# A two-layer graph network: sums on their way to the output, and adds to the output by larger rows

### Which function is being tuned?

```python
edge_index = stack([src, dst])
h = maximum(layernorm(x), 0)
x = x + attention(h, Wq, Wk, Wv, edge_index)   # 4 heads; per edge q.k, clip, exp; sums over rows = src
h = maximum(layernorm(x), 0)
x = x + sage(h, edge_index)
# attention: att = exp(clip(q.k)); out = segment_sum(att / (segment_sum(att)[rows] + 1e-8) * v, rows)
# sage:      conv(h) = segment_mean(h[src], dst) @ Wl + b + h @ Wr;  conv2(relu(conv1(h)))
```

### What was edited?

- `sums` on their way to `out` get twelve places in place of four (`last_sums`: the four `sums` and two halves of each of the four `got` buffers).
- Units are halves of whole 16-row chunks. Kept units are 48 in place of 49, late units 26 in place of 25, and both are added two at a time: 37 adds of 128 rows of 4 KB in place of 74 of 2 KB. The kept adds are spread between the late ones. x1 is loaded 4 units ahead in place of 8.
- Both key loads are cut so that 112 rows go apart from the rest; dst goes through ScalarE's queue.
- The sage stage's norm on edges subtracts the mean on VectorE (`centre`) and ScalarE applies ReLU with a scale only; `shift_e` falls away, and `x1_e` has one buffer, the centred values two.

```diff
-KEPT = ROUNDS
-LAST = UNITS + 1 - DIRECT - KEPT
+UNITS = 2 * (FULL + 1)
+KEPT = ROUNDS - 1
+LAST = UNITS - DIRECT - KEPT
 NX = 12
-X_AHEAD = 8
+X_AHEAD = 4
...
+        last_sums = [t[:, 0:TILES * D] for t in sums] + [t[:, n * TILES * D:(n + 1) * TILES * D] for t in got for n in range(2)]
+        NS = len(last_sums)
...
+            flat = src_key[:].rearrange("p a b -> p (a b)")
+            sp.wait_ge(s_fill, 1)
+            for a, z in ((0, WHOLE), (WHOLE, P - 1)):
+                sp.dma_start(flat[a:z, :], src[a * COLS:z * COLS].rearrange("(p c) -> p c", c=COLS)).then_inc(s_keys, 16)
...
-                        sp.wait_ge(last_out[s % NX], 16 * ((s - NX - DIRECT - KEPT) // NX + 1))
+                        sp.wait_ge(last_out[s % NX // 2], 16 * ((s - NX - DIRECT - KEPT) // NX + 1))
...
             def scatter_out(i):
                 scatter(OUT + i, out, lambda j: dst_row[:, i, j:j + 1],
-                        sums[(OUT + i) % NB][:, 0:TILES * D].rearrange("p (t d) -> p t d", d=D))
+                        last_sums[i % NS].rearrange("p (t d) -> p t d", d=D))
...
-            out8 = out.rearrange("(n r) w -> n (r w)", r=R8)
-
-            def add(u, of, s):
-                pool.indirect_dma_start(out=out8, out_offset=bass.IndirectOffsetOnAxis(ap=unit_row[:, u:u + 1], axis=0),
+            out16 = out.rearrange("(n r) w -> n (r w)", r=ROWS)
+
+            def add(c, of, s):
+                pool.indirect_dma_start(out=out16, out_offset=bass.IndirectOffsetOnAxis(ap=chunk_row[:, c:c + 1], axis=0),
                                         in_=of, in_offset=None, compute_op=ALU.add).then_inc(s, 16)
...
-            for f in range(LAST):
-                s = DIRECT + KEPT + f
-                pool.wait_ge(y_read, s + 1)
+            pool.wait_ge(y_read, DIRECT + KEPT)
+            kept = 0
+            for f in range(LAST // 2):
+                for t in range(kept, KEPT // 2 * f // (LAST // 2 - 1)):
+                    add(DIRECT // 2 + t, slots[:, 2 * t:2 * t + 2, :].rearrange("p t w -> p (t w)"), kept_out)
+                    kept = t + 1
+                s = DIRECT + KEPT + 2 * f
+                pool.wait_ge(y_read, s + 2)
                 after_waits()
-                add(s, xa[s % NX].rearrange("p r d -> p (r d)"), last_out[s % NX])
-                for t in range(2 * f, min(2 * f + 2, KEPT)):
-                    add(DIRECT + t, slots[:, t, :], kept_out)
+                n = s % NX
+                add(s // 2, area[:, n * HALF:(n + 2) * HALF], last_out[n // 2])
...
+            def centre(of, to, n):
+                return V.scalar_tensor_tensor(out=to, in0=bcast(mean2[:, 0:n], D), scalar=-0.5, in1=of, op0=ALU.mult, op1=ALU.add)
...
-                deviations(x1_e[i % 2][:], TILES, True)
+                deviations(x1_e[:], TILES)
...
+                centre(x1_e[:], x_mid[i % 2], TILES).then_inc(xm_ready, 1)
                 compare(b)
-                dve.wait_ge(rstd_ready, b + 1)
-                V.scalar_tensor_tensor(out=shift_e[:], in0=mean2[:, 0:TILES].unsqueeze(1).broadcast_to([P, 2, TILES]), scalar=0.5,
-                                       in1=rstd[:, 0:2 * TILES].rearrange("p (a t) -> p a t", a=2),
-                                       op0=ALU.mult, op1=ALU.mult).then_inc(shift_e_ready, 1)
...
+            def copy_last_sums(i):
+                act.wait_ge(sum_done, OUT + i + 1)
+                if i >= NS:
+                    act.wait_ge(scattered, 64 * (OUT + i - NS + 1))
+                A.copy(last_sums[i % NS], LAST_SUMS[:, 0:TILES * D]).then_inc(sums_ready, 1)
+
+            last = E - (P - 1) * COLS
+            flat = dst_key[:].rearrange("p a b -> p (a b)")
+            act.wait_ge(s_fill, 2)
+            for a, z in ((0, WHOLE), (WHOLE, P - 1)):
+                A.dma_start(flat[a:z, :], dst[a * COLS:z * COLS].rearrange("(p c) -> p c", c=COLS)).then_inc(s_keys, 16)
...
-                    ins = A.activation(h_e[i % 2][:, j, :], x1_e[i % 2][:, j, :], ACT.Relu, bias=shift_e[:, 1, j:j + 1],
-                                       scale=rstd[:, TILES + j:TILES + j + 1])
+                    ins = A.activation(h_e[i % 2][:, j, :], x_mid[i % 2][:, j, :], ACT.Relu, scale=rstd[:, TILES + j:TILES + j + 1])
...
-                    copy_sums(OUT + e - 2, LAST_SUMS, D)
+                    copy_last_sums(e - 2)
```

More of the change, by code:

```diff
@@ L13 @@
 PAD_KEY = N + TILES * P
+WHOLE = P - 16
 TABLE = -(-(PAD_KEY + 1) // (ROUNDS * P // 4)) * (ROUNDS * P // 4)
@@ L21 @@
 TAIL = (N - FULL * CHUNK) // ROWS
+TAIL_WHOLE = TAIL // 16 * 16
+PAST = (FULL + 1) * CHUNK
 NB = 4
@@ L27 @@
 ZA = TABLE * D // (ROUNDS * P)
-assert COLS == ROUNDS * TILES and FULL + 1 == ROUNDS and FULL * CHUNK + TAIL * ROWS == N
+assert COLS == ROUNDS * TILES and FULL + 1 == ROUNDS and FULL * CHUNK + TAIL * ROWS == N and (FULL + 1) * CHUNK <= TABLE
 assert TABLE * W % (ROUNDS * P) == 0 == TABLE * D % (ROUNDS * P)
@@ L43 @@
 R8 = 8
-UNIT = P * R8
-UNITS = N // UNIT
-UTAIL = (N - UNITS * UNIT) // R8
+UNITS = 2 * (FULL + 1)
 DIRECT = 24
-KEPT = ROUNDS
-LAST = UNITS + 1 - DIRECT - KEPT
+KEPT = ROUNDS - 1
+LAST = UNITS - DIRECT - KEPT
 NX = 12
-X_AHEAD = 8
+X_AHEAD = 4
 AHEAD = 30
 EDGE_FROM = DIRECT - 3
-assert UNITS * UNIT + UTAIL * R8 == N
+assert DIRECT % 2 == KEPT % 2 == LAST % 2 == NX % 2 == 0
 def pieces(j):
@@ L85, in gnn_kernel @@
         agg_sums = nc.dram_tensor("agg_sums", [TABLE, D], fp32).ap()
-        x1_dram = nc.dram_tensor("x1_dram", [N, D], fp32).ap()
+        x1_dram = nc.dram_tensor("x1_dram", [TABLE, D], fp32).ap()
         key_dram = nc.dram_tensor("key_dram", [2 * COLS, P], fp32).ap()
@@ L93, in gnn_kernel @@
         zeros = work[:, :]
+        mid = work[:, 0:R8 * D].rearrange("p (r d) -> p r d", d=D)
         eps = sb("eps", [P, 1])
@@ L118, in gnn_kernel @@
         lane = sb("lane", [P, 2])
-        unit_row = sb("unit_row", [P, UNITS + 1], i32)
+        chunk_row = sb("chunk_row", [P, FULL + 1], i32)
         cnt = sb("cnt", [P, ROUNDS, TILES])
@@ L181, in gnn_kernel @@
         shift = sb("shift", [P, R8])
-        shift_e = sb("shift_e", [P, 2, TILES])
         both_r = two(sb, "both_r", [P, TILES])
@@ L192, in gnn_kernel @@
         gT = two(sb, "gT", [P, 4 * P])
-        h_pair = gT[1][:].rearrange("p (j e d) -> p j e d", e=2, d=D)
+        h_mid, h_pair = (t[:].rearrange("p (j e d) -> p j e d", e=2, d=D) for t in gT)
+        x_mid = [t[:, :, 0, :] for t in (h_mid, h_pair)]
         hT = catT[0]
@@ L200, in gnn_kernel @@
         z_inv = sb("z_inv", [P, TILES, HEADS])
-        x1_e = [sb("x1_e", [P, TILES, D]), q_sb]
+        x1_e = sb("x1_e", [P, TILES, D])
         h_e = two(sb, "h_e", [P, TILES, D])
@@ L246, in gnn_kernel @@
         vals_ready, kept_x, kept_h = sem("vals_ready"), sem("kept_x"), sem("kept_h")
-        shift_e_ready, he_ready = sem("shift_e_ready"), sem("h_edge_ready")
+        xm_ready, he_ready = sem("x_centred"), sem("h_edge_ready")
         loaded = [sem(f"chunk_loaded{n}") for n in range(NB)]
@@ L256, in gnn_kernel @@
         kept_out = sem("kept_added")
-        last_out = [sem(f"last_added{n}") for n in range(NX)]
+        last_out = [sem(f"last_added{n}") for n in range(NX // 2)]
         def chunk_of(t):
@@ L261, in chunk_of, with all_chunks_of @@
                 t[FULL * CHUNK:N, :].rearrange("(p r) w -> p (r w)", r=ROWS)
+        def all_chunks_of(t):
+            return t[0:(FULL + 1) * CHUNK, :].rearrange("(c p r) w -> c p (r w)", p=P, r=ROWS)
         def unit_of(t, u):
[L264 to L269, removed]
+            return all_chunks_of(t)[u // 2][:, u % 2 * R8 * D:(u % 2 + 1) * R8 * D]
         def bcast(col, inner):
@@ L295, in key_row_of @@
             return flat.rearrange("(a n) -> a n", a=1).broadcast_to([P, TILES * P])
-        ALL = DIRECT + KEPT + LAST
+        ALL = UNITS
         SAGE, OUT = ROUNDS, 2 * ROUNDS
@@ L304, in _ @@
             last = E - (P - 1) * COLS
[L305 to L310, removed]
+            flat = src_key[:].rearrange("p a b -> p (a b)")
+            sp.wait_ge(s_fill, 1)
+            for a, z in ((0, WHOLE), (WHOLE, P - 1)):
+                sp.dma_start(flat[a:z, :], src[a * COLS:z * COLS].rearrange("(p c) -> p c", c=COLS)).then_inc(s_keys, 16)
+            sp.dma_start(flat[P - 1:P, 0:last], src[(P - 1) * COLS:E].rearrange("(p c) -> p c", p=1)).then_inc(s_keys, 16)
             sp.wait_ge(s_fill, 3)
@@ L337, in load_lo_row @@
                 sp.dma_start(lo_row[r % 2], row.broadcast_to([P, w])).then_inc(lo_row_in[r % 2], 16)
-            sp.dma_start(out[N:TABLE, :].rearrange("(p r) w -> p (r w)", p=P), zeros[:, 0:(TABLE - N) * D // P]).then_inc(s_out, 16)
+            sp.dma_start(out[PAST:TABLE, :].rearrange("(p r) w -> p (r w)", r=ROWS - 2), zeros[0:(TABLE - PAST) // (ROWS - 2), 0:(ROWS - 2) * D]).then_inc(s_out, 16)
             sp.wait_ge(s_b2all, 1)
@@ L346, in _, with flat @@
                     load_lo_row(c - FIND_FROM + 1)
-                for u in range(begun, min(DIRECT + (UNITS + 1 - DIRECT) * (c + 1) // ROUNDS, UNITS + 1)):
```

(76 more changed lines are left out.)

### What does the profiler show before the change?

The page is one execution under the profiler, slowest core; times in us unless marked ns, Lnnn a source line. Parts: engine busy times, 40 slices in busy tenths (PEclk is TensorE's granted clock), DMA queues, the critical chain, the costliest instruction groups (busy, mean ns, idle before and its releaser), DMA issues. The chain is left out here.

```text
span 2377.7 us, 29913 instructions
## 1 busy us (share of the span) xinstructions
PE 1450.4 (61%) x8164; PEld 1124.5 (47%) x8164; DVE 1166.5 (49%) x5383; ACT 1082.2 (46%) x2993; POOL 1853.1 (78%) x1462
## 2 busy tenths in 40 slices
PE   2466666666666653333333333349998899888884
PEld 1344454444444442332323233236787777776563
DVE  4365545565665645555554555524543433443441
ACT  3457552222222212222222222249976666666993
POOL 6778877777777776888888888867778878776787
PEclk9778777888898875555555555569999999999997
DMA  8944444444444446756656566456655555555799
GB/s 296 342 96 107 93 93 95 99 112 98 105 106 98 106 103 161 199 151 156 169 154 170 148 164 157 101 110 182 169 112 100 92 94 100 95 94 90 127 233 146
DMA packets 312686, 322.33 MB, mean 136 GB/s; under 512 B 210908, under 2 KB 215266, under 8 KB 312520
## 3 DMA queue, kind: packets, MB, share of 16 engines
q1 hardware_dynamic: 177560, 229.28, 29.4%
q0 software_dynamic: 120416, 65.25, 25.1%
q10 hardware_dynamic: 14544, 25.90, 3.5%
HBM read 175.46 MB, written 144.82 MB: 135 GB/s over the span
## 5 line engine op out<-in xcount | busy, mean ns | idle before, releaser
L965 PE MATMUL bank<-h_e,same 128*128 128x64 f32 x1960 | 345.7, 354 | 445.1 <-ACT h_e L907 443.4
L965 PEld LDWEIGHTS bank<-h_e,same 128*128 128x128 f32 x1960 | 332.3, 266 | 454.4 <-ACT h_e L907 452.6
L452 POOL DMA_INDIRECT got<-in_x,x_rows x352 | 341.3, 970 | 116.3 <-issue 100.6
L463 POOL DMA_INDIRECT agg_sums<-sums,dst_row x196 | 337.6, 1722 | 78.7 <-issue 59.2
L463 POOL DMA_INDIRECT out<-sums,dst_row x196 | 311.3, 1588 | 90.2 <-issue 89.6
L463 POOL DMA_INDIRECT att_sums<-sums,sum_row x196 | 313.9, 1601 | 68.7 <-issue 58.3
L1062 PE MATMUL bank<-catT,w 128*128 128x512 f32 x490 | 267.0, 628 | 55.4 <-ACT catT L927 53.1
L939 ACT ACTIVATE area<-area,shift,rstd 128x64 f32<-128x64 f32 x784 | 269.3, 429 | 0.5 <-DVE shift L776 0.5
L1075 PEld LDWEIGHTS bank<-w2r,gT 128*128 128x128 f32 x1568 | 209.6, 196 | 91.9 <-issue 69.5
L452 POOL DMA_INDIRECT got<-att_sums,src_key x196 | 201.5, 1028 | 62.1 <-issue 54.9
L839 ACT COPY sums<-bank 128x256 f32<-128x256 f32 (+1 forms) x147 | 55.4, 377 | 422.5 <-PE bank L965 320.3
(11 more groups left out here) (137 smaller groups left out, 2771.0 us busy)
## 6 DMA issues: line engine op xcount, KB each, us to landing
att_sums<-work SPq DMA_DIRECT2D x49, 552.5 KB
area<-att_sums SPq DMA_DIRECT2D x48, 544.0 KB, 5.3
agg_sums<-work SPq DMA_DIRECT2D x49, 520.0 KB, 2.9
key_row<-key_dram ACTq DMA_DIRECT2D x98, 256.0 KB, 4.8
area<-x_dram SPq DMA_DIRECT2D x97, 256.0 KB, 4.4
area<-agg_sums SPq DMA_DIRECT2D x97, 256.0 KB, 4.9
area<-in_x SPq DMA_DIRECT2D x48, 512.0 KB, 4.1
x_dram<-area SPq DMA_DIRECT2D x48, 512.0 KB, 2.8
```

Source lines behind the costliest of these rows:

```text
L452: pool.indirect_dma_start(out=to, out_offset=None, in_=table, in_offset=bass.IndirectOffsetOnAxis(ap=row, axis=0)).then_inc(s, 16)
L463: pool.indirect_dma_start(out=table, out_offset=bass.IndirectOffsetOnAxis(ap=row_of(j), axis=0), in_=values[:, j, :], in_offset=None, comp ...
L965: ins = T.matmul(to[:, i * width:(i + 1) * width], same[b % 2][:, pieces(j) + i * P:pieces(j) + (i + 1) * P], values[:, j, :], start=(j == ...
```

### How fast was the old version?

| what | us |
|---|---|
| time, median of 3 runs (lowest to highest) | 2374.13 (2372.23 to 2375.22) |
| the profiled execution's own time / its span | 2379.48 / 2377.7 |
| first gather on GpSimd (keys had landed by 12.66) | 14.23 |
| 960 to 1490 us (sage stage): GpSimd busy; its transfers | 433.71; 315, with some 0.3 idle before each |
| issue of scatters to `out`, first to last | 1730.6 to 2229.2 |
| outputs of late units on VectorE, first to last | 2210.4 to 2343.6 (25 of them) |
| issue of adds, last | 2368.7 |
| 2260 to 2320 us: ScalarE busy; TensorE busy; GpSimd busy | 54.30; 51.58; 50.24 |
| whole run, GpSimd's DMA queue: packets, MB, share of 16 engines | 120416, 65.25, 25.1% |

### What was predicted before the run?

The prediction took GpSimd's queue of indirect transfers to bound the last stage. About 100 us instead of 144 us after the scatters, some 38 us less, and about 5 us from the keys gave 2333 us, range 2310 to 2360.

### Did it help?

Run time stayed within half a per cent, down by 0.38%.

The changed kernel takes 2362.02 us (median of 17 runs, 2355.84 to 2371.42) against 2371.90 us for the kernel before (17 runs, 2363.38 to 2385.98). The ratio is 0.9962, with a 95% interval of 0.9947 to 0.9976: about 10 us faster, where 38 to 41 had been forecast. The profiled execution took 2359.83 us and spans 2358.0 us.

The account below looks back on a forecast made before the run.

Parts of the forecast that it names:

- After the scatters the kernel is bound by the issue of 74 adds, 137 us: Last stage: GpSimd issues 74 adds of 1.86 us each, 137 us, only after the scatters end at about 2231 us.
- Issue goes by rows, so 37 adds take 69 us in place of 137: Adds on GpSimd's queue: issue time depends on rows, not bytes, so 37 adds at 1.86 us take 69 us.
- The rival that the forecast named: Adds: a 4 KB row costs two issues and packets, still 137 us, plus late units' stall; about 2385 us; slower 0.05.
- A 4 KB packet takes some 310 ns, the adds 93 us of the engines: Transfers of the adds become the limit: 37 x 8 packets of 4 KB at 0.31 us, 93 us.
- Fourteen late units are left, 90 us with refill and landing: After the scatters: fourteen late units at about 5 us of ScalarE, 70 us, plus some 20 us refill and landing.
- The sum itself: Time after the scatters: about 100 us instead of 144 us, entered as some 38 us less; forecast time 2333 us.
- Twelve places only let late units come earlier; the scatters end where they did: Twelve places remove most of ScalarE's 96.5 us of waiting, off the chain; twelve late units fill the ring before scatters end.
- Keys in two queues give 5 us: Start: the first gather (14.2 us) comes about 5 us sooner, and the GpSimd-bound attention stage passes that on.
- Centring is worth nothing: Sage stage: no gain, since 315 transfers fill 528 of 530 us of GpSimd's queue.

### Why was the prediction wrong, and where it held?

**The main cause: with half the adds, issue no longer set the time after the scatters, but the next limit lay at 143.6 us and not at the forecast 100. It is the late units, whose x1 loads share the DMA engines with the adds.** Call the time from the issue of the last scatter to the end the tail. The forecast was 2333 us (2310 to 2360) from a tail of about 100 us; the time is 2362.0 us, 0.9962 of before (0.9947 to 0.9976), and the tail in the trace went from 148.5 to 143.6 us. Six kernels:

| the changed kernel with | adds in the tail | bytes added, MB | tail, us | median time, us |
|---|---|---|---|---|
| nothing else | 37 | 19.4 | 143.6 | 2362.0 |
| 74 adds by 2 KB rows | 74 | 19.4 | 149.0 | 2362.4 |
| ready late pairs ahead of all kept adds | 37 | 19.4 | 143.4 | 2360.3 |
| four places for sums | 37 | 19.4 | 141.8 | 2353.2 |
| kept adds of half the bytes | 37 | 13.1 | 124.7 | 2340.7 |
| no kept adds | 13 | 6.8 | 114.0 | 2329.4 |

(19.4 MB is 74 x 128 rows of 2 KB; the other rows are counted likewise. The last two kernels leave kept units out of the output.) With the same 37 adds, neither their order nor the places move the tail, and fewer bytes shorten it. The second row has another limit: there GpSimd issued its 74 adds back to back to the end, 27.5 us past the last late output. In the changed kernel GpSimd instead waited 64.1 us for late units.

Point by point:

- *After the scatters the kernel is bound by the issue of 74 adds, 137 us.* Right: before the change GpSimd waited 1.5 us for late units in that stretch, and with 2 KB rows put back issue sets the tail again.
- *Issue goes by rows, so 37 adds take 69 us in place of 137.* Right: 1,554 ns an add, whatever the row. But it bought nothing measurable: with the adds by 2 KB rows the kernel took 2362.4 us, as with 4 KB, since the next limit lay close behind. The rival that the forecast named, two issues for a 4 KB row and 2385 us, was wrong in the issue; that late units would stall behind their full ring was right.
- *A 4 KB packet takes some 310 ns, the adds 93 us of the engines.* Near (37 x 8 x 0.31 is 92): 330 ns by an estimate from the queue's share, that is 37 x 8 x 0.33 = 98 us. Two packets of 2 KB take 390 ns by the same estimate, so pairing saves the engines 15%.
- *Fourteen late units are left, 90 us with refill and landing, beside 93 us of adds; so about 100 us in place of 144 follow the scatters.* **This is the step that failed, in two terms.** First, the late units' own time was mis-sized: nine were put out before the scatters ended and seventeen remained, since an output waits until the unit three further on has its x1. Without the kept adds the tail is 114.0 us: 20.7 to the first of the seventeen outputs, 82.2 from there to the last (5.1 us a unit, as forecast), 11.1 to the end. Second, I set the adds and the late units side by side as if the longer of the two would be the tail. They share the DMA engines, and the 21.5% of the engines' time that loads took in the trace of before was left out of the sum. A load of x1 took 30.9 us beside the adds against a median of 4.8, and the seventeen outputs took 110.7 us in place of 82.2. That is most of the other 29.6 us; half the bytes in the kept adds gave 18.9 of them back. Together 14 and 30 make the 44 us by which 143.6 exceeds 100.
- *The sum itself.* From 144 to 100 is 44 us, which the forecast entered as 38; with 5 us for the keys, 38 gives 2331 us and not 2333. Neither slip matters beside the 44 us missed.
- *Twelve places only let late units come earlier; the scatters end where they did.* Wrong in both halves. The units did come earlier (nine were put out by 2184 us), but with four places the tail was no longer: 141.8 us. And the scatters became slower: 513.9 us from the first issue to the last (512.6 to 520.2 in the six traces with twelve places) against 498.6 before and 503.1 with four places put back. That kernel took 2353.2 us, 0.9915 of before (0.9886 to 0.9944): the places cost about 9 us. Each round of scatters waits for the landing of the round before, and while TensorE ran ahead, its loads kept the DMA engines busier (loads' queue 34.7% of 16 engines from 1700 to 2100 us; 30.4% there with four places, and 31.7% from 1730 to 2130 us before). That the landing came later for this reason fits the rows, but wasn't isolated.
- *Keys in two queues give 5 us.* Right in kind, and more than forecast: the first gather starts at 6.6 in place of 14.2 us, and the sage stage 8.0 us sooner, so the whole of it is handed on. In the trace of before the last key landed at 12.66 us. The Trainium skill, DMA: Bandwidth & Descriptors, "Why a DMA increments its semaphore by 16 and not by 1", says that a transfer is split over the largest number of engines up to 16 that divides the row counts of both its sides, so 127 rows go to one engine and 112 to sixteen. The trace agrees as far as it goes: the load cut at 112 rows was done by 5.02 us. How much of the gain is the cut and how much the second queue was not separated.
- *Not in the forecast: the first chunk of sums.* Before, the first loads of `att_sums` in the sage stage (one of 106 rows among them) landed after a median of 17.7 us and VectorE waited 3.4 us for them; after, with 128 rows for every chunk, 4.8 us and no such wait. From the stage's first gather to its first scatter it took 28.9 us before, 22.9 after. That these 6 us come from the chunks is read from the traces, not isolated.
- *Centring is worth nothing.* Nearly: with the sage norm put back as it was, the kernel took 2369.7 us (0.9984 of before, 0.9968 to 1.0001, which overlaps the changed kernel's interval), and the stage's scatters 5.6 us longer than the mean of six traces with centring.

As an estimate, the 10 us are made up of about 8 at the start, 6 in the first round of the sage stage and 5 from centring, less 9 for the places, and nothing measurable from the pairs. That these add up to 10 is in part luck: the terms come from single traces and from medians, and some 12 us of the sage stage, between two traces that lie 10 us too far apart, are unexplained. I had put 38 of 41 us on the pairs and the earlier late units.

### What carries over to other kernels?

Before halving the number of transfers on a queue, look for the limit that comes next: add up what the DMA engines themselves have to do in that stretch, all queues together. Here that was some 98 us of adds and 30 us of loads in a tail of 143.6 us, so fewer and larger transfers moved the wait from the issuing engine to whoever needed the data. Of two streams that share the engines, the engines' work is to be added, and each stream's own time is not what it takes alone: the seventeen outputs took 82.2 us without the kept adds and 110.7 us beside them. Count by the order in the program how many units a ring lets through: twelve places let nine be put out. More places let a producer run ahead only as far as the next full ring, and here the scatters took some 10 us longer with them.

### What did the runs show of the hardware?

- From 2150 us to the end, an indirect add from SBUF to HBM was issued in 1.55 us whether its 128 rows had 256 bytes, 2 KB or 4 KB (1,553 to 1,557 ns before and after the change). In the sage stage, scatters of 256-byte rows took 1.72 us on average before and 1.65 after.
- In these tails a packet of 2 KB in such an add took about 0.195 us of an engine and one of 4 KB about 0.33 us; both are estimates from the queue's share of time.
- A load of 256 KB with a median of 4.8 us over the run took up to 30.9 us beside adds of 4 KB rows, up to 14.6 us beside the same bytes in 2 KB rows, whose issue took twice as long, and up to 11.0 us without the kept adds.
- Twelve places in place of four made the same chain of scatters 9.5 to 17.1 us longer (512.6 to 520.2 against 503.1 us, one trace).
